# A six-part transformer decoder on one core: the fifth stage's loads reordered and chunked, its token statistics moved into the fourth stage's loop, and one wait moved

### Which function is being tuned?

```python
x = x + _L1_attn_ref(_layernorm(x), ...)              # the fourth stage
x = x + _L1_xattn_ref(_layernorm(x), ctx, ctx, ...)   # the fifth stage
# fourth stage, per token:
merged = concatenate([p_w, p_w * cos(k_val * theta), p_w * sin(k_val * theta)])
cs = cumsum(merged, axis=1)
out_re = sum(state_re * q_re + state_im * q_im, axis=-1) * norm_scale
out_im = sum(state_im * q_re - state_re * q_im, axis=-1) * norm_scale
y = einsum(out_re, W_re) + einsum(out_im, W_im)
x = x + (y_val * silu(y_gate)).reshape(b, l, -1) @ W_out
# fifth stage, 16 query heads and 4 key heads of 16 channels:
q, k = rope(rms_norm(q, q_norm_w)), rope(rms_norm(ctx, k_norm_w))
out = softmax(causal(q @ k.T * scale)) @ v
x = x + out.reshape(B, T, C) @ w_out.T
```

### What was edited?

The fifth stage loads its tables first, then the keys and values of the first four tiles, then the output weights; the other three chunks of four tiles are loaded from the attention block, ahead of the feed-forward weights. Each load or chunk has a semaphore, and GpSimd and TensorE wait for what they use. `bn_stats` of a tile is taken in the fourth stage's loop, at the end of the step in which the tile's rows are complete, and the block of the fifth stage's statistics skips it. SyncE no longer waits for the moved query rows at the end of the preparing block; VectorE does, ahead of its first product in the loop.

```diff
--- before.py
+++ after.py
@@ -929,6 +929,9 @@
+ROWS_CHUNK = 4
 
 def attention16(core, mode, tag, mv, rstd, factor, w, zT=None, mT=None, beside=None, prefetch=None):
@@ -1104,7 +1107,7 @@
                     .then_inc(roped, 1)
 
             if not own:
-                pool.wait_ge(w["loaded"], 64)
+                pool.wait_ge(w["tables_in"], 16)
             steps(pool, [(residual, 0), (beside.gpsimd, 2)] if own else [(rope, 0)])
 
         @block.scalar
@@ -1181,7 +1184,7 @@
             pe.wait_ge(masks, 2)
             if not own:
                 keep_busy()
-                pe.wait_ge(w["loaded"], 64)
+                pe.wait_ge(w["wo_in"], 16)
 
             def project(i, rnd, k):
 
@@ -1214,6 +1217,8 @@
 
             def turn_qk(i, rnd, k):
                 pe.wait_ge(roped, i + 1)
+                if i % ROWS_CHUNK == 0:
+                    pe.wait_ge(w["rows_in"][i // ROWS_CHUNK], 32)
                 wait(pe, q_out, i)
                 wait(pe, k_out, i)
                 for c in range(NC):
@@ -1822,9 +1827,6 @@
                         src, dst = slice(b * S, (b + 1) * S), slice((1 - b) * S, (2 - b) * S)
                         sp.dma_start(q_rows[dst, g * TG:(g + 1) * TG, :, 1, :, :], q_odd[src, g % 2, :, :, :, :]) \
                             .then_inc(q_moved[g % 2], 16)
-                for moved in q_moved:
-                    sp.wait_ge(moved, 64)
-
             @block.tensor
             def _(pe):
                 pe.wait_ge(w_in, LOADS)
@@ -2116,6 +2118,9 @@
 
                         wait(dve, red_done, u - 1)
                         dve.wait_ge(c_full, 2 * u + n_ + 1)
+                        if isinstance(u, int) and u == 0 and n_ == 0:
+                            for moved in q_moved:
+                                dve.wait_ge(moved, 64)
                         src = c_ps[:, n_, :, :].rearrange("p a (k c) -> p a k c", c=H * M)
                         nc.vector.tensor_tensor(
                             with_q[:, half, :, :, :, :, :].rearrange("p (a n) q j s c -> p n a q (j s) c", n=2)
@@ -2138,8 +2143,16 @@
                     nc.vector.tensor_tensor(core.x[:, bass.ds(i, 1), :], core.x[:, bass.ds(i, 1), :],
                                             o_ps[:, D:2 * D].unsqueeze(1), ALU.add).then_inc(added, 1)
 
+                def gather_stats(u, i, half):
+                    if half == 0:
+                        return
+                    dve.wait_ge(added, i + 1)
+                    nc.vector.bn_stats(core.stats[:, bass.ds(i, 1), :].rearrange("p t n -> p (t n)"),
+                                       core.x[:, bass.ds(i, 1), :].rearrange("p t n -> p (t n)"))
+
                 run_steps(dve, UNITS, [(reduce, 4), (add, 8), (fraction(0), 0), (products(0), 2),
-                                       (fraction(1), 0), (products(1), 2)])
+                                       (fraction(1), 0), (products(1), 2), (gather_stats, 8)])
+                core.stats_ready = True
 
             @block.gpsimd
             def _(pool):
@@ -2322,19 +2335,31 @@
         shift = room.sb("shift", [P, NT])
         wo = room.sb("wo", [P, NC, D])
         vbd = room.sb("vbd", [P, NT, 2, KV, 2, E + 1])
-        (loaded,) = room.sems("loaded")
+        (tables_in, wo_in) = room.sems("tables_in", "wo_in")
+        rows_in = room.sems(*[f"rows_in{n}" for n in range(NT // ROWS_CHUNK)])
+
+        def load_rows(sp, n):
+            tiles = slice(n * ROWS_CHUNK, (n + 1) * ROWS_CHUNK)
+            sp.dma_start(keys[:, tiles, :].rearrange("p t d -> p (t d)"),
+                         core.early_keys[:, n * ROWS_CHUNK * D:(n + 1) * ROWS_CHUNK * D]).then_inc(rows_in[n], 16)
+            size = ROWS_CHUNK * 2 * KV * 2 * (E + 1)
+            sp.dma_start(vbd[:, tiles, :, :, :, :].rearrange("p t b v h e -> p (t b v h e)"),
+                         core.early_values[:, n * size:(n + 1) * size]).then_inc(rows_in[n], 16)
 
         def load_early(sp):
-            sp.dma_start(keys[:, :, :].rearrange("p t d -> p (t d)"), core.early_keys).then_inc(loaded, 16)
-            sp.dma_start(tables[:, :, :].rearrange("p a n -> p (a n)"), core.early_tables).then_inc(loaded, 16)
-            sp.dma_start(vbd[:, :, :, :, :, :].rearrange("p t b v h e -> p (t b v h e)"), core.early_values) \
-                .then_inc(loaded, 16)
-            sp.dma_start(wo[:, :, :], ins["L1_woT"].rearrange("(c p) n -> p c n", p=P)).then_inc(loaded, 16)
+            sp.dma_start(tables[:, :, :].rearrange("p a n -> p (a n)"), core.early_tables).then_inc(tables_in, 16)
+            load_rows(sp, 0)
+            sp.dma_start(wo[:, :, :], ins["L1_woT"].rearrange("(c p) n -> p c n", p=P)).then_inc(wo_in, 16)
+
+        def load_others(sp):
+            for n in range(1, NT // ROWS_CHUNK):
+                load_rows(sp, n)
+            prefetch(sp)
 
         token_stats(core, mv, rstd, "s5n", "eps_rms5", factor, prefetch=load_early)
         attention16(core, "L1", "s5a", mv, rstd, factor,
                     {"q_cos": tables[:, 0, :], "q_sin": tables[:, 1, :], "shift": shift, "keys": keys, "wo": wo,
-                     "values": vbd, "loaded": loaded}, prefetch=prefetch)
+                     "values": vbd, "tables_in": tables_in, "wo_in": wo_in, "rows_in": rows_in}, prefetch=load_others)
         core.stats_ready = True
```

### Where does the old version spend its time?

How to read it: one execution, slowest core, us unless ns; L and a number is a source line. 1 busy time by engine, 2 the same in 40 slices (tenths; PEclk the granted TensorE clock), 3 DMA queues, 4 the chain that set the end, 5 groups by cost and what they waited for, 6 DMA issues and landing times. The chain is left out here.

```text
span 1780.3 us, 37048 instructions
## 1 busy us (share of the span) xinstructions
PE 1593.2 (89%) x14668; PEld 1284.0 (72%) x14668; DVE 1089.6 (61%) x1746; ACT 864.7 (49%) x1466; POOL 671.8 (38%) x527
## 2 busy tenths in 40 slices
PE   4999999999996887799999787999986898999997
PEld 3888888888885565677788464566663675888886
DVE  6667767677776888566442558999993564111111
ACT  2555545555452665555422346667662663322222
POOL 0021121211212562531422155999992430323232
PEclk9999999999997998899999789999997997999999
DMA  3011111111112200000101120000002800000001
GB/s 103 16 54 60 42 62 50 41 62 59 43 51 93 91 2 26 8 12 10 40 25 80 43 48 1 2 2 1 2 2 107 287 2 1 1 1 1 1 0 47
DMA packets 71391, 70.26 MB, mean 39 GB/s; under 512 B 24624, under 2 KB 64176, under 8 KB 70624
## 3 DMA queue, kind: packets, MB, share of 16 engines
q1 hardware_dynamic: 71264, 68.46, 12.0%
HBM read 46.03 MB, written 19.27 MB: 37 GB/s over the span
## 5 line engine op out<-in xcount | busy, mean ns | idle before, releaser
L624 POOL TENSOR_TENSOR s_w_parts<-s_w_raw,s_w_parts 128x768 fp32r<-128x768 f32 x16 | 29.7, 1856 | 429.4 <-ACT s_w_parts L576 429.4
L1426 DVE TENSOR_TENSOR s6f_hid<-s6f_act_sb,s6f_u_ps 128x512 f32<-128x512 f32 x64 | 44.0, 688 | 219.4 <-PE s6f_u_ps L1377 219.4
L1449 POOL TENSOR_TENSOR s6f_hid_parts<-s6f_hid,s6f_hid_parts 128x512 fp32r<-128x512 f32 x64 | 82.6, 1291 | 226.0 <-ACT s6f_hid_parts L1415 226.0
L2157 POOL TENSOR_TENSOR s4b_with_q<-s4b_with_q 128x1024 f32<-128x1024 f32 x64 | 150.8, 2379 | 0.6 <-DVE s4b_with_q L2120 0.6
L2120 DVE TENSOR_TENSOR s4b_with_q<-s4b_c_ps,s_q_rows 128x2048 f32<-128x2048 f32 x64 | 146.1, 2284 | 0.8 <-PE s4b_c_ps L2251 0.7
L500 PE MATMUL s_v_ps<-s_wv_parts,s_xnT 128*128 128x256 f32 x768 | 104.7, 286 | 12.1 <-ACT s_v L605 6.5
L559 PE MATMUL s_o_ps<-s_w_parts,s_zT 128*128 128x256 f32 x768 | 110.0, 293 | 3.7 <-DVE x_rows L663 3.7
L1415 ACT ACTIVATE s6f_hid_parts<-s6f_hid 128x512 fp32r<-128x512 f32 x64 | 40.5, 632 | 145.0 <-PE s6f_o_ps L1397 140.8
L500 PEld LDWEIGHTS s_v_ps<-s_wv_parts,s_xnT 128*128 128x128 f32 x768 | 97.1, 191 | 17.7 <-ACT s_v L605 9.7
L1397 PEld LDWEIGHTS s6f_o_ps<-s6w_parts,s6f_hid_parts 128*128 128x128 f32 x768 | 99.2, 188 | 6.8 <-issue 1.0
L559 PEld LDWEIGHTS s_o_ps<-s_w_parts,s_zT 128*128 128x128 f32 x768 | 96.8, 192 | 8.5 <-issue 4.3
(11 more groups left out here) (324 smaller groups left out, 3992.8 us busy)
## 6 DMA issues: line engine op xcount, KB each, us to landing
stored_weights<-s1q_halves SPq DMA_DIRECT2D x16, 768.0 KB, 3.7
s6w_parts<-stored_weights SPq DMA_DIRECT2D x32, 384.0 KB, 8.0
s1q_packed<-in_codes SPq DMA_DIRECT2D x8, 384.0 KB, 4.3
s1q_scale<-in_scale_rows SPq DMA_DIRECT2D x8, 384.0 KB, 4.9
s3p_raw<-in_ffn_pieces SPq DMA_DIRECT2D x8, 384.0 KB, 8.6
early_values<-s_vbd SPq DMA_DIRECT2D x1, 2176.0 KB, 11.4
s_vbd<-early_values SPq DMA_DIRECT2D x1, 2176.0 KB, 12.7
x_rows<-in_x SPq DMA_DIRECT2D x1, 2048.0 KB, 8.4
```

The lines of the kernel that those rows point to most:

```text
L1426: nc.vector.tensor_tensor(hid[:, f % 2, :], act_sb[:, f % 2, :], u_ps[:, f % 2, :], ALU.mult) \
L1449: nc.gpsimd.tensor_tensor(hid_parts[:, f % 2, 1, :], hid[:, f % 2, :], hid_parts[:, f % 2, 0, :], ALU.subtract).then_inc(low_done, 1)
L2157: nc.gpsimd.tensor_tensor(with_q[:, half, :, 0, :, n_, :], with_q[:, half, :, 0, :, n_, :], with_q[:, half, :, 1, :, 1 - n_, :], op).then_ ...
```

### How fast was the old version?

| what | value |
| --- | --- |
| median of 3 runs | 1783.52 us |
| profiled execution, time / span | 1782.1 us / 1780.3 us |
| busy in the span: TensorE, VectorE, ScalarE, GpSimd | 89%, 61%, 49%, 38% |
| mean granted clock of TensorE | 0.962 |
| GpSimd's combining in the loop, L2157 | 64 times 2379 ns, 0.6 us idle before them in all |
| VectorE's products in the loop, L2120 | 64 times 2284 ns, 0.8 us idle before them in all |
| loads of the fifth stage, issue to landing | keys 2048 KB 7.6 us, tables 256 KB 8.0 us, values 2176 KB 12.7 us, output weights 256 KB 13.1 us |
| one move of query rows, 256 KB | 3.6 us from issue to landing |

### What did the forecast say?

The prediction took GpSimd's combining to set the fourth stage's loop pace, and waits and loads to bound the stage borders. 3.2 + 0.5 + 7.0 - 1.8 - 0.4 = 8.5 us gave 1775.0 us, range 1770.5 to 1780.0.

### What happened to the run time?

Run time stayed within half a per cent, down by 0.47%.

The changed kernel takes 1776.49 us (median of 5 runs, 1775.25 to 1778.38) against 1783.52 us before. The ratio is 0.9953 with a 95% interval of 0.9935 to 0.9971, so it is faster by 0.3 to 0.65%, some 7 us by the medians. The profiled execution of after took 1778.38 us, the slowest of the five, with a span of 1776.6 us.

The account below looks back on a forecast made before the run.

Parts of the forecast that it names:

- the first: Fourth stage's loop start, without SyncE's wait for the moved query rows: 3.2 us off the path, up to 0.5 us more by clock.
- the second: Fifth stage's start, tables first and rows in chunks: first transposition 7.0 us earlier, 5.0 us of it from the statistics.
- the price of the statistics: bn_stats in the fourth stage's loop: 1.8 us on the path and 0.4 us behind the last addition.
- The moved wait: End of the fourth stage's preparation: the last two issues end it near 1061.1; 3.2 us gained, up to 0.5 us by clock.
- The fifth stage's start: Loads land near 1373, the first transposition waits for the warming products' end near 1376.5: 7.0 us earlier, statistics' 5.0 included.
- The statistics in the loop: Fourth stage's loop: 16 bn_stats, 5.33 us, mostly hidden in VectorE's idle time as GpSimd sets the pace; 1.8 us on path.
- What follows moves forward unchanged: Behind the first transposition: attention and last feed-forward move forward with it, the stored weights in time either way; no size of its own.

### Why was the prediction right, and where it was not?

The forecast was 1775.0 us, a gain of 8.5 us; measured were 1776.49 us and 7.0 us by the medians. The traces give 7.26 us up to the attention's first transposition. The main cause of the gain is that two borders between blocks were shortened: 4.41 us where the fourth stage's loop begins and 7.31 us where the fifth stage begins, less 4.46 us that the statistics cost in the loop and at its end.

That the time came out within 1.5 us is in part luck. Of the sum's terms the first was 0.7 us too small, the second 0.3 us too small and the price of the statistics 2.3 us too small, so the errors partly made up for each other; and the two profiled executions are 3.7 us apart and not 7.0 us, mainly since the unchanged code ahead of the change took 2.85 us longer in the one after. Executions of the kernel before alone lie between 1776.25 and 1790.53 us, longer the lower TensorE's mean granted clock was (0.965 to 0.955), and all five of the changed kernel had 0.963 or 0.964, so how much of the 7.0 us the shorter borders make is not shown more closely than by the traces.

**The moved wait: forecast 3.2 us and up to 0.5 us by the clock; 4.41 us measured.** The forecast took the wait of SyncE for the moved query rows off the path and let VectorE wait ahead of its first product, when the rows have long landed. That was right, and both of its sizes were a little low: 3.47 us came up to the loop's first product and 0.94 us behind it. With this part alone the kernel took 1778.34 us against 1783.92 us, and the loop's first product came 1.78 us behind the start of VectorE's last work instead of 5.25 us. TensorE had idled only 1.82 us instead of 5.29 us and kept the higher clock, 2.4 GHz: up to the first running sum the granted clock was 1.00, where it had been 0.82 in the kernel before. Its first three matmuls took 0.94 us instead of 1.62 us, and with the next steps this made the 0.94 us. The Trainium skill says in "TensorE: Matmul & The Clock Gate", section "What's actually happening", that the array is throttled by default and that activity releases the throttle; by that, a shorter idle time is worth more than its own length, and the trace agrees, with 4.41 us gained for 3.47 us.

**The fifth stage's start: forecast 7.0 us, the statistics' 5.0 us included; 7.31 us measured.** The forecast said that with the tables first and the rows in chunks the loads would no longer end the wait, and that the warming products would. That is what the trace shows, though the output weights, the last of the early loads, landed 8.4 us behind the block's start, some 2 us later than forecast, and 1.2 us ahead of the first transposition. The statistics' block became 5.31 us shorter, and the way from the warming products to the first transposition 2.00 us. The two parts need each other. With the statistics moved alone, the rope (GpSimd's rotation of the query rows) waited for the last load, and the kernel took 1789.18 us against 1783.92 us; with the loads alone it took 1779.76 us, and the first transposition came only 2.40 us earlier.

**The statistics in the loop: forecast 1.8 us on the path; 4.01 us measured.** This is the step that failed. The forecast counted VectorE's idle time, about 0.23 us per unit of half a tile, as room for 0.17 us of statistics, because GpSimd set the pace. In the changed kernel GpSimd does not set it. With a quarter of GpSimd's combining left out, additions still came 16.92 us apart, and GpSimd idled 36.7 us instead of 11.1 us before its group that waits for ScalarE. What lengthens the round is VectorE's own work: in the loop's steady part additions come 16.60 us apart in the four traces without the statistics, and 16.9 us in the four with them. The loop as a whole scatters more than that, 285.50 to 287.06 us without the statistics and 290.09 to 290.18 us with them and GpSimd's full combining, so their price in it is 3.0 to 4.7 us. Two stretches of VectorE's timeline show it, first of the kernel before, then of after, each from one addition on:

```profile
1217.72 0.41 DVE L2138 TENSOR_TENSOR x_rows<-x_rows,s4b_o_ps 128x256 f32 x1
1218.05 0.68 DVE L2106 SCALAR_TENSOR_TENSOR s4b_frac<-s4b_whole,s4b_turns_ps 128x512 f32<-128x512 f32 x1
...
1221.17 0.69 DVE L2106 SCALAR_TENSOR_TENSOR s4b_frac<-s4b_whole,s4b_turns_ps 128x512 f32<-128x512 f32 x1 [0.23 <-ACT s4b_whole L2183]
...
1232.12 2.29 DVE L2130 TENSOR_REDUCE s4b_red<-s4b_with_q 128x256 f32<-128x2048 f32 x1 [0.28 <-POOL s4b_with_q L2157]
1234.32 0.41 DVE L2138 TENSOR_TENSOR x_rows<-x_rows,s4b_o_ps 128x256 f32 x1
```

```profile
1201.24 0.41 DVE L2143 TENSOR_TENSOR x_rows<-x_rows,s4b_o_ps 128x256 f32 x1
1201.86 0.69 DVE L2108 SCALAR_TENSOR_TENSOR s4b_frac<-s4b_whole,s4b_turns_ps 128x512 f32<-128x512 f32 x1 [0.21 <-ACT s4b_whole L2196]
...
1204.98 0.69 DVE L2108 SCALAR_TENSOR_TENSOR s4b_frac<-s4b_whole,s4b_turns_ps 128x512 f32<-128x512 f32 x1 [0.24 <-ACT s4b_whole L2196]
...
1207.79 0.42 DVE L2150 BATCH_NORM_STATS2 x_stats<-x_rows  x1
1208.12 2.27 DVE L2135 TENSOR_REDUCE s4b_red<-s4b_with_q 128x256 f32<-128x2048 f32 x1
...
1218.15 0.41 DVE L2143 TENSOR_TENSOR x_rows<-x_rows,s4b_o_ps 128x256 f32 x1
```

The round was 1234.32 - 1217.72 = 16.60 us with waits of 0.23 and 0.28 us; it is 1218.15 - 1201.24 = 16.91 us with waits of 0.21 and 0.24 us. The statistics of a tile hold VectorE for 0.33 us (1207.79 to 1208.12) and lengthen the round by 0.31 us: nearly the full price. The 0.28 us that VectorE waited for GpSimd are gone, but a wait for ScalarE of nearly the same length stands behind the addition now. Which step of ScalarE or TensorE holds it back was not isolated. In the kernel before no run shortened GpSimd's work, so it is not shown that GpSimd had no share in the pace there; the room that the forecast saw was not there either way. GpSimd was not slowed: its combining took 2381 ns per operation before and 2383 ns after in the same stretches. The next fence has the loop of before from 1080 to 1310 us, with the window's length and then busy time (count) of TensorE, its weight loads, VectorE, ScalarE and GpSimd, and at the end granted clock, DMA share and GB/s.

```profile
1080.00:1310.00 230.00, 208.78 (x2594) 138.63 (x2587) 223.46 (x153) 160.21 (x244) 217.83 (x133) 0.99 0.01 2
```

The Trainium skill says in "Perfetto Trace Analysis", section "Identifying the Most-Contended Engine", that the engine with the highest occupancy is to be taken as the bottleneck. By that rule it is VectorE, with 223.46 us against GpSimd's 217.83 us, and the trace and the run with less combining agree. The forecast had looked at the smallest idle time ahead of one group of GpSimd, 0.6 us, and passed over the 7.3 us that stand ahead of another.

**What follows moves forward unchanged: forecast; not quite so.** Behind the first transposition the attention took 1.80 us longer than before, and the last feed-forward part 1.09 us less. The attention's length went with the granted clock in its first and last steps: 98.5 us in the two kernels in which the clock stayed at 1.00 as long as TensorE had work, and 101.65 us where it fell to 0.50 some 6 us behind the first transposition and again some 90 us behind it. Why it fell is open. The longer attention outweighs what the statistics' move had gained up to there, 1.43 us in the traces: without it, and with all else of the change, the kernel took 1774.82 us. The intervals of the two ratios, 0.9935 to 0.9971 and 0.9927 to 0.9966, overlap, so no more can be said than that the move of the statistics, with the rest of the change in place, does not pay measurably. That the clock is the cause is read from eight traces that fit, and not from a run in which the clock alone was changed: keeping TensorE busy ahead of the attention brought the first transposition 2.25 us forward and the time to 1772.53 us, but the clock fell again later and the attention stayed at 100.96 us.

### What carries over to other kernels?

Idle time of an engine inside a loop that engines share is room for more work only if it isn't a wait in that engine's own round; compare the busy time of each engine over the stretch, and price work added to the fullest one in full. Where single executions scatter by more than the gain, cut both traces at the same points of the program and compare the stretches that the change touches. Where several things end one wait, such as statistics, loads and warming products here, taking one away brings only the distance to the next, and it may even cost: read the second and the third in line before pricing the first. A wait that ends a block holds all engines; moved to the one instruction that needs the data, it costs nothing when the data have landed by then.

### What did the hardware show that was not expected?

A `bn_stats` of 256 elements shows 0.42 to 0.43 us when it stands alone between other work, but 16 in a row took 5.33 us, 0.33 us each, and in the loop the next operation starts 0.33 us behind its start. The record of one is longer than what it costs.

Two kernels, the change without the statistics' move and the new loads alone, came out of 10.4 us of idle TensorE and then its warming products, and kept a granted clock of 1.00 over the attention's first 20 us. In the changed kernel, with 5.55 us of idle time ahead of the same products, it fell to 0.50 some 6 us behind the first transposition, while TensorE's busy time in each of these 6 us was the same as in the other two. The idle time ahead does not decide it alone: the moved wait alone also had 10.41 us of it, with 2.19 us more behind the warming products, and its clock fell there too. The Trainium skill says in "TensorE: Matmul & The Clock Gate", section "What's actually happening", that the number of products at the low clock varies from run to run of the same kernel; the runs here show such a spread as well, with a mean granted clock of 0.955 to 0.965 in 40 executions of the kernel before. No two traces of one kernel were taken, so it is open how much of the difference belongs to the kernel and how much to the run.
